# A new order for the work of an attention unit: scores, values, values' projection, then queries and keys

## The chip, the cores and the metric

The kernel runs on one core of a Trainium2 chip. The metric is the device time of one execution in microseconds (us), from the first to the last instruction and what lies around them. Each time is the median of the runs shown with it.

## What is computed

Input `x` is 32 x 256 tokens of 128 floats. Three residual stages follow one another:

```python
x = x + 0.5 * ffn(layernorm(x))          # 8 experts, top 2 of each token
x = x + attn(layernorm(x))
x = x + 0.5 * ffn(layernorm(x))          # the same experts

def attn(x):                             # one block; H = 16 heads of 64
    x = x + linear_attention(layernorm(x, ln1), Wq, Wk, Wv, Wo)
    h = layernorm(x, ln2)
    return x + gelu(h @ Wf1) @ Wf2

# linear attention, phi = elu + 1, causal (cumulative) over 256 tokens:
# num = Q @ cumsum(K V);  den = max(Q . cumsum(K), 1e-6);  out = (num / den) @ Wo
```

Matrices of a float32 product that must keep its precision are split into a high and a low part, and three products are added.

## The kernel before

`macaron_kernel` runs three phases in turn: `ffn_phase`, `attention_phase`, `ffn_phase`. Each phase is one block with a hand-written instruction list for each engine; engines meet only by semaphores, and each engine works off its own list in order. The order of the work is therefore the order in which the loops of `attention_phase` write it down.

`attention_phase` keeps `x` on the chip and goes over 32 sequences of 256 tokens (`NB`). A sequence is four units (`UNITS`), a unit four heads in two pairs (`cc`). Normalised tokens `z` are transposed into the one bank `slot_ps` and become `hT` (ScalarE), split into `hT_hi` and `hT_lo` (VectorE, `split_hT`). For a pair, `project_qk` (L918) makes queries and keys in the bank `proj_ps`: six matmuls on the full 128 x 128 array. ScalarE empties the bank with an exponential and a relu (`phi_parts`), VectorE joins the two to `qk` (`phi`, L1263). `scores` (L935) multiplies keys with queries in 64-row tiles into two of the four banks `s_ps`. VectorE multiplies them by the causal mask into `sc` (`mask_scores`, L1269); GpSimd adds two blocks of it (`sum_blocks`, L1162) for the denominators. `values` (L947) multiplies `sc` with `vals` in 64-column tiles into `num_ps`, `denominators` (L963) sums `sc` in 32-column tiles into `den_ps`, a quarter in each unit. `project_v` (L928) makes a quarter of the values, again on the full array and in `proj_ps`; ScalarE copies it.

What remains of a sequence ("the rest") is done while the next one's units run, through the one bank `slot_ps`: `broadcast` (L901) spreads the reciprocal denominators over the heads, four pieces, each used by VectorE's `weigh` on `num`; `output_product` (L909) multiplies by Wo; VectorE adds the residual (`a_nat`) and normalises it (`normalise("C")` into `an`, whose inverse deviation GpSimd makes in `inverse_std`); `an` is transposed, made `h2`, and `ffn_up`, GELU and `ffn_down` (L885, L893) close the sequence with an add into `x`. Before the change the rest of a sequence runs in the next sequence's iteration too, with `ffn_down` one iteration later; the first iteration works on zeros in place of a predecessor (GpSimd zeroes `gel`, `xa`, `num` and a part of `y` for it), and a tail after the loop does the last sequence's rest, with broadcasts and `ffn_up` spread over the free `s_ps` banks.

In a unit TensorE's order (from L1000 on) is: scores of pair 0, its query/key projection for two units on, a fill; scores of pair 1, the projection, a fill; `values`; `denominators`; `project_v`; a fill. The fills are the pieces of the rest.

## Time and profile before

| | us |
|---|---|
| median of 3 runs (2220.58 to 2222.28) | 2220.92 |
| the profiled execution: its own time | 2222.23 |
| the profiled execution: its span | 2219.8 |
| TensorE matmuls, busy | 1802.1 |
| TensorE weight loads, busy | 1413.5 |
| VectorE, busy | 1526.9 |
| ScalarE, busy | 1026.7 |
| GpSimd, busy | 948.6 |

How to read it: busy times are sums over the span, and the three phases have different limits. Matmuls are pipelined and a row's duration holds the way through the array too, so the step from one matmul's start to the next one's start tells what it occupies. In a timeline row an "xN" merges N neighbours of one line; a 32-bit product is two instructions. A bracket at the end of a row gives the idle time ahead of it and what ended it.

### The profile page before, as it was taken

To read this page: it belongs to the slowest core of one execution; us is meant where nothing else is said; L and a number is where in the kernel's file an instruction comes from. 1 tells how busy PE (TensorE), PEld (TensorE's weight loads), DVE (VectorE), ACT (ScalarE), POOL (GpSimd) and SP (SyncE) were. 2 spreads that over 40 slices of the span, in tenths; PEclk is the share of its full clock that TensorE was granted. 3 is DMA by queue.
4 is the path that set the end of the run, shared out by engine and by line. 5 is a ranking of instruction groups with operands and counts; after the bars stand their busy time and mean duration, and the time that the engine had idled before them with its cause. 6 is when DMAs were issued, how large, how long until landed. Compare 5 with 4: busy or idle time off the path is not lost. (4 is left out here: it accounts for less than half of the span.)

```text
span 2219.8 us, 36234 instructions
## 1 busy us (share of the span) xinstructions
PE 1802.1 (81%) x12619; PEld 1413.5 (64%) x12619; DVE 1526.9 (69%) x4255; ACT 1026.7 (46%) x1754; POOL 948.6 (43%) x1035
## 2 busy tenths in 40 slices
PE   4442999984999999999999999999984443999970
PEld 2332777763777777777777777777773332777750
DVE  6663777765777777777777777777756553777753
ACT  1211766652555455454554555545541111666650
POOL 5775455555232332232323323232214774455560
PEclk9999999996999999999999999999995555999995
DMA  5534577641000000000000000000000114666637
GB/s 160 181 125 170 205 249 241 227 142 45 6 11 6 11 11 6 11 6 11 11 6 10 11 6 11 1 1 1 1 1 27 49 48 168 213 221 223 229 135 230
DMA packets 89310, 190.29 MB, mean 86 GB/s; under 512 B 15869, under 2 KB 54442, under 8 KB 78122
## 3 DMA queue, kind: packets, MB, share of 16 engines
q1 hardware_dynamic: 60202, 141.68, 19.1%
q0 software_dynamic: 18176, 37.79, 5.0%
q10 hardware_dynamic: 10752, 8.52, 1.1%
q8 instruction: 101, 1.65, 0.3%
q14 instruction: 79, 0.65, 0.1%
HBM read 131.08 MB, written 56.85 MB: 85 GB/s over the span
## 5 line engine op out<-in xcount | busy, mean ns | idle before, releaser
L503 POOL DMA_INDIRECT expert_rows<-f_rows_out,f_dest x312 | 311.3, 998 | 291.6 <-DVE f_rows_out L722 218.6
L1273 DVE TENSOR_TENSOR at_sc<-at_s_ps,at_mask 128x384 f32<-128x384 f32 x516 | 262.7, 551 | 139.6 <-PE at_s_ps L944 134.2
L1087 ACT ACTIVATE at_exps<-at_proj_ps 128x512 f32<-128x512 f32 x258 | 153.5, 595 | 370.9 <-PE at_proj_ps L925 363.7
L1165 POOL TENSOR_TENSOR at_sc<-at_sc 128x512 f32<-128x512 f32 x129 | 177.2, 1373 | 306.3 <-DVE at_sc L1273 303.7
L435 ACT ACTIVATE f_hid<-f_up_ps,f_w 128x512 f32<-128x512 f32 x312 | 214.7, 688 | 171.0 <-PE f_up_ps L344 161.1
L497 POOL DMA_INDIRECT sent_rows<-f_xn,f_slot x256 | 250.4, 978 | 92.3 <-issue 74.7
L1267 DVE SCALAR_TENSOR_TENSOR at_qk<-at_exps,at_relus 128x512 f32<-128x512 f32 x260 | 208.8, 803 | 53.4 <-ACT at_relus L1088 53.4
L699 DVE TENSOR_TENSOR f_hid_lo<-f_hid,f_hid_hi 128x512 fp32r<-128x512 f32 x312 | 208.2, 689 | 14.4
L941 PE MATMUL at_s_ps<-at_qk 64*128 64x256 f32 x1032 | 181.8, 429 | 3.8 <-DVE at_sc L1273 2.7
L955 PE MATMUL at_num_ps<-at_sc,at_vals 128*64 128x256 f32 x1024 | 160.5, 392 | 0.0
L695 DVE CAST f_hid_hi<-f_hid 128x512 fp32r<-128x512 f32 x156 | 66.7, 428 | 132.5 <-ACT f_hid L435 131.2
L1088 ACT ACTIVATE at_relus<-at_proj_ps 128x512 f32<-128x512 f32 x258 | 152.7, 592 | 0.0
L278 PE MATMUL f_in_ps<-ident,f_xn 128*128 128x128 f32 x128 | 35.6, 433 | 131.0 <-DVE f_xn L538 131.0
L1092 ACT ACTIVATE at_vals<-at_proj_ps 128x512 f32<-128x512 f32 x128 | 76.4, 597 | 130.8 <-PE at_proj_ps L933 130.8
L354 PE MATMUL f_down_ps<-f_hid_hi,f_w 128*128 128x512 f32 x312 | 129.2, 414 | 0.0
L914 PE MATMUL at_slot_ps<-wo,at_num 128*128 128x128 f32 x1056 | 124.9, 277 | 2.1 <-DVE at_num L1280 2.1
L342 PE MATMUL f_up_ps<-f_eT_hi,f_w 128*128 128x512 f32 x312 | 124.6, 399 | 0.0
L343 PE MATMUL f_up_ps<-f_eT_lo,f_w 128*128 128x512 f32 x312 | 124.6, 399 | 0.0
L344 PE MATMUL f_up_ps<-f_eT_hi,f_w 128*128 128x512 f32 x312 | 124.5, 399 | 0.0
L914 PEld LDWEIGHTS at_slot_ps<-wo,at_num 128*128 128x128 f32 x1056 | 122.3, 194 | 2.2 <-issue 2.2
L355 PE MATMUL f_down_ps<-f_hid_lo,f_w 128*128 128x512 f32 x312 | 123.3, 395 | 0.0
L408 ACT ACTIVATE f_xT_hi<-f_in_ps 128x512 fp32r<-128x512 f32 x32 | 19.1, 597 | 225.2 <-PE f_in_ps L278 225.2
(263 smaller groups left out, 4626.1 us busy)
## 6 DMA issues: line engine op xcount, KB each, us to landing
f_w<-split_weights SPq DMA_DIRECT2D x78, 1028.0 KB, 5.0
f_got<-sent_rows SPq DMA_DIRECT2D x78, 264.0 KB, 4.7
split_weights<-f_split SPq DMA_DIRECT2D x8, 1024.0 KB, 4.5
at_taken<-expert_rows SPq DMA_DIRECT2D x64, 128.0 KB, 2.1
f_w<-expert_rows SPq DMA_DIRECT2D x32, 256.0 KB, 4.0
expert_rows<-f_rows_out,f_dest POOLq DMA_INDIRECT x312, 3.3
sent_rows<-f_pads ACTq DMA_DIRECT2D x16, 264.0 KB, 5.1
x<-in_L_attn_x SPq DMA_DIRECT2D x16, 256.0 KB, 4.1
```

Of the source, the lines that this page charges most:

```text
L435: A(hid[:, c, :], up_ps[n % 4][:, :], ACT.Silu, bias=w[:, i % RING_W, 4 * HID + c:4 * HID + c + 1].bitcast(FP32)).then_inc(s_silu, 1)
L497: g.indirect_dma_start(out=k.sent[:, :], out_offset=bass.IndirectOffsetOnAxis(slot[:, t * TQ + q, j:j + 1], 0), in_=xn[:, t % RING_XN, q, ...
L503: g.indirect_dma_start(out=k.back[:, :], out_offset=bass.IndirectOffsetOnAxis(dest[:, i % RING_DEST, q:q + 1], 0), in_=rows_out[:, i % RIN ...
L699: tt(hid_lo[:, n % HC, :], hid[:, n % HC, :], hid_hi[:, n % HC, :].bitcast(FP32), ALU.subtract).then_inc(s_lo, 1)
L914: last = mm(slot_ps[:, q * P:(q + 1) * P], num[:, par, c // 2, cols], k.wo[:, c, :], start=(c == 0), stop=(c == PAIRS - 1))
L941: mm(o[:, 0:BT], qk[r, i, 1, 0:P], qk[r, i, 0, :], start=True, stop=True)
L955: mm(o[r, :], vals[:, u // 2, 0, v], flat(s4[:, 0:2, :]), start=True, stop=False)
L1087: A(exps[:, c % 2, :], bank[:, :], ACT.Exp).then_inc(s_exp, 1)
L1088: A(relus[:, c % 2, :], bank[:, :], ACT.Relu).then_inc(s_proj_out, 1)
L1165: g.tensor_tensor(sc[:, par, :, 3, :], sc[:, par, :, 1, :], sc[:, par, :, 2, :], ALU.add).then_inc(s_sum, 1)
L1267: stt(full, exps[:, c % 2, :], 1.0, relus[:, c % 2, :], ALU.min, ALU.add).then_inc(s_phi, 1)
L1273: last = tt(flat(sc[:, par, 2 * cc + half, 0:3, :]), s_ps[2 * cc + half][:, 0:3 * P], flat(mask[:, :, :]), ALU.mult)
```

## The change

TensorE's order in a unit becomes: scores of both pairs, `values`, the values' projection, then both query/key projections (for three units on), all projections in two banks in turn (`proj_ps`, in place of one bank and `den_ps`). The denominators of a sequence are summed in one piece, between the two scores groups of the next sequence's first unit, into `num_ps`; the ring `sc` grows from two to six units to keep what they need. Broadcasts 0 and 1 stand in unit 0, 2 and 3 in unit 1. `z` and `an` are transposed in one piece in unit 3, ahead of `values`. `ffn_up(2)` moves to the next sequence's unit 0, `ffn_down` to unit 1. ScalarE writes `hT_hi` and `h2_hi` itself, in place of VectorE's casts. The loops run two iterations longer and leave out what has no predecessor or successor; the zeroing and the separate tail go. `num` uses memory of the raw weights. GpSimd clears the first phase's semaphores after sequence 0. The diff, cut to its core (the new loops of TensorE, ScalarE and VectorE are whole):

```diff
-        sc = sb("sc", [P, 2, 4, 4, P])
-        num = sb("num", [P, 2, UNITS, 2 * BT])
+        sc = sb("sc", [P, RING_SC, 4, 4, P])
+        head_sel_f = sc[:, RING_SC - 1, :, :, :].rearrange("p a b n -> p (a b n)")[:, 0:AH].rearrange("p (c h d) -> p c h d", c=PAIRS, h=2)
+        num = [k.raw1, k.raw2.rearrange("p a c n -> p a (c n)")]
...
-        proj_ps, num_ps, den_ps, slot_ps = ps("proj"), ps("num"), ps("den"), ps("slot")
+        proj_ps, num_ps, slot_ps = [ps(f"proj{i}") for i in range(2)], ps("num"), ps("slot")
...
-        fills_before = (0, 2, 5, 7)
-        first_banks = [proj_ps, s_ps[0], s_ps[1], s_ps[2]]
-        first_fills = [("qk", 0), ("qk", 1), ("v", 0), ("qk", 2), ("qk", 3), ("v", 1)]
+        LAST = UNITS * NB
+        first = [("qk", 0, 0), ("qk", 0, 1), ("v", 0, 0, 0), ("qk", 1, 0), ("qk", 1, 1), ("qk", 2, 0), ("qk", 2, 1), ("v", 0, 0, 1)]
+        def projected(g):
+            s, u = g // UNITS, g % UNITS
+            there = [("qk", g + 3, cc) for cc in range(2) if g + 3 < LAST]
+            ahead = s + (u + 2) // UNITS
+            return ([("v", ahead, ((u + 2) // 2) % 2, u % 2)] if ahead < NB else []) + there
+        number = {what: n for n, what in enumerate(first + [w for g in range(LAST) for w in projected(g)])}
+        def proj_bank(n):
+            return (proj_ps + s_ps)[n] if n < 6 else proj_ps[n % 2]
...
+        def fills(s):
+            return (["up2"] * has_down(s) + ["b0", "b1"] * has_rest(s) + ["down"] * has_down(s) + ["b2", "b3", "out"] * has_rest(s)
+                    + ["z_an"] * (has_z(s) or has_rest(s)) + ["up0"] * has_rest(s))
+        def fill(s, what):
+            return 3 + sum(len(fills(i)) for i in range(s)) + fills(s).index(what)
...
-            def transpose_slot(src, bank=slot_ps):
-                for q in range(BQ):
-                    last = nc.tensor.transpose(bank[:, q * P:(q + 1) * P], src(q), k.ident[:, :])
+            def transpose_slot(z_too=True, an_too=False):
+                for src, first_col in ([(z, 0)] if z_too else []) + ([(an, BT)] if an_too else []):
+                    for q in range(BQ):
+                        last = nc.tensor.transpose(slot_ps[:, first_col + q * P:first_col + (q + 1) * P], src[:, q, :], k.ident[:, :])
                 last.then_inc(s_slot, 1)
...
+            def project(what):
+                n = number[what]
+                bank = proj_bank(n)
+                if n >= 6:
+                    pe.wait_ge(s_proj_out, n - 5 if n < 8 else n - 1)
...
+            def scores(n):
+                pe.wait_ge(s_phi, n + 1)
+                if n >= 2:
+                    pe.wait_ge(s_masked, n - 1)
...
+            def denominators(s):
+                pe.wait_ge(s_sum, UNITS * (s + 1))
+                pe.wait_ge(s_num_out, UNITS * (s + 1))
+                for u in range(UNITS):
+                    for j in range(4):
+                        last = mm(num_ps[32 * j:32 * j + 32, 0:BT], den_sel[:, u, :], sc[:, (UNITS * s + u) % RING_SC, j, 0:4:3, :],
+                                  start=(u == 0), stop=(u == UNITS - 1))
                 last.then_inc(s_quad, 1)
...
+                    g = UNITS * s + u
+                    if g + 1 < LAST:
+                        scores(2 * (g + 1))
+                    if u == 0 and has_rest(s):
+                        denominators(s - 1)
+                    if g + 1 < LAST:
+                        scores(2 * (g + 1) + 1)
+                    if u == 0 and has_down(s):
+                        pe.wait_ge(s_gelu, 2 * (s - 2) + 1)
+                        ffn_up(2)
+                    if u == 3 and (has_z(s) or has_rest(s)):
+                        if has_z(s):
+                            pe.wait_ge(s_z, s + 3)
+                        if has_rest(s):
+                            pe.wait_ge(s_an, s)
+                        else:
+                            pe.wait_ge(s_hT_hi, 2)
+                        transpose_slot(has_z(s), has_rest(s))
+                    if u == 1 and has_down(s):
+                        pe.wait_ge(s_gelu, 2 * (s - 2) + 2)
+                        if has_rest(s):
+                            pe.wait_ge(s_o, 4 * (s - 1) + 2)
+                        ffn_down()
+                    if s < NB:
+                        pe.wait_ge(s_masked, 2 * g + 2)
+                        pe.wait_ge(s_num_out, g)
+                        if u == 0 and has_rest(s):
+                            pe.wait_ge(s_den, s)
+                        if u % 2 == 0:
+                            pe.wait_ge(s_proj_out, number["v", s, u // 2, 1] + 1)
+                        values(g)
+                    if u == 2 and has_rest(s):
+                        pe.wait_ge(s_o, 4 * (s - 1) + 4)
+                        output_product((s - 1) % 2)
+                    v = ("v", s + (u + 2) // UNITS, ((u + 2) // 2) % 2, u % 2)
+                    if v in number and s < NB:
+                        project(v)
+                    if u == 0 and has_rest(s):
+                        pe.wait_ge(s_rparts, s)
+                        if has_down(s):
+                            pe.wait_ge(s_gelu, 2 * (s - 2) + 2)
+                        else:
+                            pe.wait_ge(s_hT_hi, s + 2)
+                        broadcast(0)
+                    if u == 1 and has_rest(s):
+                        if has_down(s):
+                            pe.wait_ge(s_x, s - 1)
+                        else:
+                            pe.wait_ge(s_o, 4 * (s - 1) + 2)
+                        broadcast(2)
+                    if ("qk", g + 3, 0) in number:
+                        project(("qk", g + 3, 0))
+                    if u == 3 and has_rest(s):
+                        pe.wait_ge(s_h2_lo, s)
+                        if has_z(s):
+                            pe.wait_ge(s_hT_hi, s + 3)
                         ffn_up(0)
+                    if ("qk", g + 3, 1) in number:
+                        project(("qk", g + 3, 1))
+                    if u == 0 and has_rest(s):
+                        pe.wait_ge(s_o, 4 * (s - 1) + 1)
+                        broadcast(1)
+                    if u == 1 and has_rest(s):
+                        pe.wait_ge(s_o, 4 * (s - 1) + 3)
                         broadcast(3)
...
+            def z_out(i):
+                if i >= 1:
+                    act.wait_ge(s_hT_lo, i)
+                affine(hT[:, :], ROW_G1, slot_ps[:, 0:BT], s_hT)
+                affine(hT_hi[:, i % 2, :], ROW_G1, slot_ps[:, 0:BT], s_hT_hi)
...
+                    g = UNITS * s + u
+                    if u == 0 and has_down(s):
+                        gelu(s, "up2", 2)
                         A(warm[:, 0:1], k.minus_half[:, 0:1], ACT.Exp)
+                    if u == 3 and (has_z(s) or has_rest(s)):
+                        act.wait_ge(s_slot, fill(s, "z_an"))
+                        if has_rest(s):
+                            affine(h2[:, :], ROW_G2, slot_ps[:, BT:2 * BT], s_h2)
+                            affine(h2_hi[:, :], ROW_G2, slot_ps[:, BT:2 * BT], s_h2_hi)
+                        if has_z(s):
+                            z_out(s + 2)
+                    if s < NB:
+                        act.wait_ge(s_num, g + 1)
+                        A(num[s % 2][:, u, :], num_ps[:, :], ACT.Copy).then_inc(s_num_out, 1)
+                        for what in projected(g):
+                            out_of(what)
+                    if u == 3 and has_rest(s):
+                        A(warm[:, 1:2], k.minus_half[:, 0:1], ACT.Gelu)
+                        gelu(s, "up0", 0)
...
+                    g = UNITS * s + u
+                    if u == 3 and rest:
+                        normalise("C", s, lambda q: an[:, q, :], lambda q: a_nat[:, q, :], s_an)
+                    if ("qk", g + 2, 1) in number:
+                        phi(2 * (g + 2) + 1)
+                    if g + 1 < LAST:
+                        mask_scores(2 * (g + 1))
+                    if u == 0 and ahead:
+                        dve.wait_ge(s_added, s + 3)
+                        stats("A", lambda q: k.x[:, xc(s + 2, q)])
+                    if u == 0 and rest:
+                        dve.wait_ge(s_quad, s)
+                        ts(den[:, :], num_ps[:, 0:BT], EPS_DEN, None, ALU.max).then_inc(s_den, 1)
+                        dve.wait_ge(s_den, s)
                         v.reciprocal(rden[:, :], den[:, :]).then_inc(s_rden, 1)
+                        dve.wait_ge(s_rden, s)
                         v.tensor_copy(rden_hi[:, :], rden[:, :]).then_inc(s_rhi, 1)
+                        dve.wait_ge(s_rhi, s)
                         split_rden()
+                    if g + 1 < LAST:
+                        mask_scores(2 * (g + 1) + 1)
+                    if u == 0 and rest:
+                        weigh(s, 0)
+                    if u == 1 and down:
+                        dve.wait_ge(s_slot, fill(s, "down"))
+                        dve.wait_ge(s_xa, s - 1)
                         tt(k.x[:, xc(s - 2)], slot_ps[:, 0:BT], flat(xa[:, :, :]), ALU.add).then_inc(s_x, 1)
+                    if u == 1 and ahead:
                         normalise("A", s + 3, lambda q: y[:, (s + 2) % NRING, q, :], lambda q: k.x[:, xc(s + 2, q)], s_y)
                         dve.wait_ge(s_y, s + 3)
                         stats("B", lambda q: y[:, (s + 2) % NRING, q, :])
+                    if u == 1 and rest:
+                        weigh(s, 2)
+                    if u == 2 and ahead:
+                        normalise("B", s + 3, lambda q: z[:, q, :], lambda q: y[:, (s + 2) % NRING, q, :], s_z)
+                    if u == 2 and rest:
+                        dve.wait_ge(s_slot, fill(s, "out"))
+                        tt(flat(a_nat[:, :, :]), slot_ps[:, 0:BT], flat(y[:, (s - 1) % NRING, :, :]), ALU.add).then_inc(s_a, 1)
+                        dve.wait_ge(s_a, s)
+                        stats("C", lambda q: a_nat[:, q, :])
+                    if u == 3 and rest:
+                        dve.wait_ge(s_h2, s)
+                        dve.wait_ge(s_h2_hi, s)
+                        tt(h2_lo[:, :], h2[:, :], h2_hi[:, :].bitcast(FP32), ALU.subtract).then_inc(s_h2_lo, 1)
+                    if u == 3 and ahead:
+                        hT_low(s + 2)
+                    if u == 2 and rest:
+                        dve.wait_ge(s_st["C"], s)
+                        aggregate("C")
+                    if ("qk", g + 3, 0) in number:
+                        phi(2 * (g + 3))
+                    if u == 0 and ahead:
+                        dve.wait_ge(s_st["A"], s + 3)
+                        aggregate("A")
+                    if u == 0 and rest:
+                        weigh(s, 1)
+                    if u == 1 and ahead:
                         dve.wait_ge(s_st["B"], s + 3)
                         aggregate("B")
+                    if u == 1 and rest:
+                        weigh(s, 3)
+                    if u == 2 and rest:
+                        tt(flat(xa[:, :, :]), flat(a_nat[:, :, :]), k.x[:, xc(s - 1)], ALU.add).then_inc(s_xa, 1)
...
```

## Rows read from the trace of the kernel before

**Rows 1.** The page: granted TensorE clock in 40 slices of the span, in tenths.

```profile
PEclk9999999996999999999999999999995555999995
```

**Rows 2.** The stretch of one sequence: length, busy us (instructions) by engine, PEclk, DMA.

```profile
560.36:594.72 34.36, 34.17 (x294) 26.77 (x293) 26.06 (x58) 18.00 (x31) 10.37 (x13) 1.00 0.03 10
```

**Rows 3.** TensorE's timeline, one unit: start us, us, line, count.

```profile
800.92 3.73 PE L914 MATMUL at_slot_ps<-wo,at_num 128*128 128x128 f32 x32
804.59 0.70 PE L941 MATMUL at_s_ps<-at_qk 64*128 64x256 f32 x4
805.12 0.39 PE L944 MATMUL at_s_ps<-at_qk 64*128 64x128 f32 x4
805.44 0.39 PE L923 MATMUL at_proj_ps<-at_hT_hi,at_wq_hi 128*128 128x256 f32 x1
805.66 0.28 PE L924 MATMUL at_proj_ps<-at_hT_lo,at_wq_hi 128*128 128x256 f32 x1
...
806.14 0.28 PE L925 MATMUL at_proj_ps<-at_hT_hi,at_wk_lo 128*128 128x256 f32 x1
806.35 0.65 PE L955 MATMUL at_num_ps<-at_sc,at_vals 128*64 128x256 f32 x4
806.83 0.39 PE L960 MATMUL at_num_ps<-at_sc,at_vals 128*64 128x128 f32 x4
807.05 0.60 PE L955 MATMUL at_num_ps<-at_sc,at_vals 128*64 128x256 f32 x4
807.48 0.39 PE L960 MATMUL at_num_ps<-at_sc,at_vals 128*64 128x128 f32 x4
807.80 0.64 PE L966 MATMUL at_den_ps<-at_sc,at_den_sel 128*32 128x256 f32 x8
808.37 0.50 PE L931 MATMUL at_proj_ps<-at_wv_hi,at_hT_hi 128*128 128x512 f32 x1
808.70 0.39 PE L932 MATMUL at_proj_ps<-at_wv_hi,at_hT_lo 128*128 128x512 f32 x1
...
809.16 0.38 PE L882 MATMUL at_slot_ps<-ident,at_z 128*128 128x128 f32 x2
```

**Rows 4.** The timeline in the prologue: two scores groups back to back.

```profile
536.15 0.39 PE L944 MATMUL at_s_ps<-at_qk 64*128 64x128 f32 x4
...
536.37 0.60 PE L941 MATMUL at_s_ps<-at_qk 64*128 64x256 f32 x4
...
536.81 0.39 PE L944 MATMUL at_s_ps<-at_qk 64*128 64x128 f32 x4
```

**Rows 5.** Who waited for whom, 800 to 1200 us: total us, times, longest.

```profile
PEld at_proj_ps L923 <- ACT at_relus L1088: 6.6, 23, 0.3
```

**Rows 6.** VectorE's timeline in the tail, around the last output product.

```profile
1654.01 0.42 DVE L1417 TENSOR_TENSOR at_a_nat<-at_slot_ps,at_y 128x256 f32<-128x256 f32 x1 [5.62 <-PE at_slot_ps L914]
...
1656.32 0.60 DVE L1248 TENSOR_SCALAR at_an<-at_a_nat,at_mv_C,at_rs_C 128x128 f32<-128x128 f32 x2 [1.09 <-POOL at_rs_C L1160]
```

**Rows 7.** The timeline: emptying a query/key bank, then `phi`.

```profile
801.12 0.60 ACT L1087 ACTIVATE at_exps<-at_proj_ps 128x512 f32<-128x512 f32 x1 [1.40 <-PE at_proj_ps L925]
...
802.24 0.69 DVE L1267 SCALAR_TENSOR_TENSOR at_qk<-at_exps,at_relus 128x512 f32<-128x512 f32 x1 [0.92 <-ACT at_relus L1088]
```

**Rows 8.** The timeline: the reciprocal of the denominators.

```profile
816.97 1.75 DVE L1347 RECIPROCAL at_rden<-at_den 128x256 f32<-128x256 f32 x1
```

**Rows 9.** The timeline at the stage's two ends.

```profile
522.50 4.47 DVE L1253 CAST at_hT_hi<-at_hT 128x256 fp32r<-128x256 f32 x1 [0.24 <-ACT at_hT L1097]
...
539.93 1.23 PE L941 MATMUL at_s_ps<-at_qk 64*128 64x256 f32 x4 [2.73 <-DVE at_sc L1273]
...
1666.03 0.42 DVE L1430 TENSOR_TENSOR x<-at_slot_ps,at_xa 128x256 f32<-128x256 f32 x1 [7.22 <-PE at_slot_ps L898]
```

**Rows 10.** The timeline: `sum_blocks` and the normalising of `an` beside it.

```profile
809.42 1.27 POOL L1165 TENSOR_TENSOR at_sc<-at_sc 128x512 f32<-128x512 f32 x1
...
809.49 1.54 DVE L1248 TENSOR_SCALAR at_an<-at_a_nat,at_mv_C,at_rs_C 128x128 f32<-128x128 f32 x2 [0.86 <-POOL at_rs_C L1160]
```

More of the change, by code:

```diff
@@ L913, in output_product @@
                         cols = slice((c % 2) * BT + q * P, (c % 2) * BT + (q + 1) * P)
-                        last = mm(slot_ps[:, q * P:(q + 1) * P], num[:, par, c // 2, cols], k.wo[:, c, :],
+                        last = mm(slot_ps[:, q * P:(q + 1) * P], num[par][:, c // 2, cols], k.wo[:, c, :],
                                   start=(c == 0), stop=(c == PAIRS - 1))
                 last.then_inc(s_slot, 1)
-            def project_qk(c, b, bank):
-                w = slice(c * P, (c + 1) * P)
-                for i, (hi, lo) in enumerate(((wq_hi, wq_lo), (wk_hi, wk_lo))):
-                    o = bank[:, i * BT:(i + 1) * BT]
-                    mm(o, hi[:, w], hT_hi[:, b, :], start=True, stop=False)
-                    mm(o, hi[:, w], hT_lo[:, b, :], start=False, stop=False)
-                    last = mm(o, lo[:, w], hT_hi[:, b, :], start=False, stop=True)
-                last.then_inc(s_proj, 1)
@@ L958, in values @@
                         v = slice(h * DH, (h + 1) * DH)
-                        r, s4 = slice(half * DH, (half + 1) * DH), sc[:, u % 2, 2 * cc + half, :, :]
+                        r, s4 = slice(half * DH, (half + 1) * DH), sc[:, g % RING_SC, 2 * cc + half, :, :]
                         last = mm(o[r, P:BT], vals[:, u // 2, 1, v], s4[:, 2, :], start=False, stop=True)
                 last.then_inc(s_num, 1)
-            def denominators(u):
-                for j in range(4):
-                    last = mm(den_ps[32 * j:32 * j + 32, 0:BT], den_sel[:, u, :], sc[:, u % 2, j, 0:4:3, :],
-                              start=(u == 0), stop=(u == UNITS - 1))
+            def denominators(s):
[5 more added lines that the diff above has]
+                                  start=(u == 0), stop=(u == UNITS - 1))
@@ L1061, in _ @@
-            pe.wait_ge(s_gelu, 2 * NB + 2)
-            ffn_down()
-            pe.wait_ge(s_rparts, NB + 1)
-            pe.wait_ge(s_masked, 8 * NB + 2)
-            for i in range(UNITS):
-                broadcast(i, s_ps[i])
-            pe.wait_ge(s_x, NB + 1)
-            pe.wait_ge(s_o, 4 * NB + 4)
-            output_product(1)
-            pe.wait_ge(s_an, NB + 1)
-            transpose_slot(lambda q: an[:, q, :])
-            pe.wait_ge(s_h2_lo, NB + 1)
-            ffn_up(0, s_ps[0])
@@ L1330, in _ @@
             v.tensor_reduce(low_rows[:, :], low_rows_4[:, :], AXIS_X, ALU.add).then_inc(s_low_rows, 1)
-            dve.wait_ge(s_zero, 4)
             dve.wait_ge(s_head_sel, 1)
             dve.wait_ge(s_low_rows, 1)
-            for s in range(NB):
+            for s in range(NB + 2):
+                ahead, rest, down = has_z(s), has_rest(s), has_down(s)
                 for u in range(UNITS):
-                    fill = FILLS * s + fills_before[u] + 2
-                    proj = 12 * s + 3 * u + len(first_fills)
-                    if u == 0:
-                        dve.wait_ge(s_quad, 4 * s + 1)
-                        ts(den[:, :], den_ps[:, 0:BT], EPS_DEN, None, ALU.max).then_inc(s_den, 1)
-                    dve.wait_ge(s_quad, 4 * s + u + 1)
-                    if u == 0:
-                        dve.wait_ge(s_den, s + 1)
+                    g = UNITS * s + u
[12 more added lines that the diff above has]
+                        dve.wait_ge(s_den, s)
@@ L1405, in _ @@
-            dve.wait_ge(s_den, NB + 1)
-            v.reciprocal(rden[:, :], den[:, :]).then_inc(s_rden, 1)
-            dve.wait_ge(s_rden, NB + 1)
-            v.tensor_copy(rden_hi[:, :], rden[:, :]).then_inc(s_rhi, 1)
-            dve.wait_ge(s_rhi, NB + 1)
-            split_rden()
-            dve.wait_ge(s_slot, n + 1)
-            dve.wait_ge(s_xa, NB + 1)
-            tt(k.x[:, xc(NB - 2)], slot_ps[:, 0:BT], flat(xa[:, :, :]), ALU.add).then_inc(s_x, 1)
-            for i in range(UNITS):
-                weigh(i, n + 2 + i, 4 * NB, 1, s_ps[i])
```

370 lines of the change are left out of this document (115 added, 255 removed).

## The prediction

> **What bounds the kernel now.** I read the page first, the slices of the span: TensorE's granted clock is at nine tenths or more from the first slice to the thirtieth, the attention stage among them, but for one slice at its start [rows 1]. Then the stretch table, cut at one `output_product` and the next: a sequence takes 34.36 us, TensorE is busy 34.17 of them, VectorE 26.06, ScalarE 18.00, GpSimd 10.37 [rows 2]. A later output product starts at 800.92 [rows 3], seven times 34.36 after that at 560.36, so the loop of 32 is one period, bound by TensorE. A busy TensorE may still be badly used, so the third view is its timeline over one unit, start to start [rows 3].
>
> There each group of matmuls pays at its borders. A scores group (64-row tiles) spends 0.53 us from its first line to L944 and 0.32 from there to the next group [rows 3]; where two scores groups stand back to back, in the prologue, the same steps take 0.44 and 0.22 [rows 4]. After scores the first query/key matmul takes 0.22, the later ones 0.12 (0.48 for four); the last one before `values` 0.21 [rows 3]. Inside `values` (64-column tiles) L955 and L960 take 0.43 and 0.22, at the borders 0.48 and 0.32; the first value-projection matmul after denominators takes 0.33, its successors 0.23 [rows 3]. So a change of tile shape costs 0.1 on each side: full array to scores 0.2, scores to full 0.2, full to `values` 0.14, `values` to denominators and on to the full array 0.1 each at the neighbours and 0.14 inside the denominators (0.57 for a stream of about 0.43). A group that follows one of the same shape pays nothing, though it too stands behind a semaphore.
>
> **The change, part by part.**
>
> *Fewer shape changes.* Per unit, before: full, scores, full, scores, full, values, denominators, full. That is 0.2 x 4 + 0.14 + 0.34 = 1.28 us; four units 5.1, and 0.2 more where `ffn_up` splits values from denominators: 5.3. After: scores twice, values, then value projection and queries/keys in one run: 0.2 (in) + 0.2 (scores to values) + 0.2 (out) = 0.6, four units 2.4. In units 0, 1 and 3 a fill on the full array (`ffn_up(2)`, `ffn_down`, the transposes) sits between scores and values: 0.34 instead of 0.2, 0.4 in all. The denominators between the two scores groups of unit 0 are two more changes, 0.4. Sum 3.2; saved 2.1. Three of these borders (scores to values, scores to denominators and back) no row shows; they lie between 0 and 0.4 each, as one change by way of the full array costs, and I take 0.2, the usual change: plus or minus 0.5 a sequence. No matmul of the steady loop goes: the denominators are the same 16 in one piece, the streams are unchanged.
>
> *The old waits.* Twice a sequence a query/key group finds `proj` not yet emptied: 6.6 us of load waits in 400 us [rows 5], 11.6 sequences, so 0.57 each, of which some 0.3 reaches the matmuls. Two projection banks remove that. TensorE's floor is then 34.36 - 2.1 - 0.3 = 32.0.
>
> *New waits.* I walked one sequence through all queues in the new order, by the durations of the rows; TensorE's units come to 8.8, 7.8, 8.8 and 6.6 us. Three places are late or tight.
> (a) Unit 3 transposes `z` and `an` in one piece, before `values`. From the read of the output product to the end of normalising `an` it is 2.91 us (1654.01 to 1656.92), and the transposes follow at once [rows 6]. In unit 2 the product ends 2.2 us before the unit does and the two scores of unit 3 add 1.5, so `an` alone would be in time. But VectorE's queue has `phi` of the first query/key group and `xa` ahead of `normalise C`: that group ends 0.8 before unit 2 does, ScalarE needs some 0.2 + 1.1 before `phi` (801.12 to 802.24) [rows 7], then `phi` 0.65, `xa` 0.4, normalise 0.6. `an` is there 2.25 us into unit 3, wanted at 1.5: TensorE idles 0.75.
> (b) Unit 0: `den` is read, then reciprocal 1.75 [rows 8], its two splits, the second mask, `weigh(0)`: done 8.3 us into the unit, where `broadcast(1)` comes up at 8.4. No wait, and no slack. `weigh(1)` ends 1.75 into unit 1, where `ffn_down` is wanted at 1.5: 0.3.
> (c) Small ones (`ffn_up(0)` behind `h2_lo`, GpSimd's `add_back` beside `phi`): 0.1.
> Together 1.1: a period of 33.1, 1.26 below today's.
>
> *What costs nothing.* `hT_hi` and `h2_hi` move from VectorE's casts to ScalarE (about 1.1 us a sequence); it has 16 us to spare [rows 2], and in unit 3 `qk1` still finds its bank emptied. The two activation-table loads a sequence stay two: the second GELU of a sequence runs next to the first of its pair, across the boundary. Scores ring of six: a slot is reused a unit after its denominators. GpSimd: `sum_blocks` now stands ahead of the `inverse_std` of its unit; each of those is wanted a unit or 1 us later, and it is busy 10.4 of 34. SP's queue and its loads of `taken` are untouched. If VectorE lost its 6 us of cover, each of these would show in (a) or (b).
>
> *The ends.* GpSimd's zeroing of `gel`, `xa`, `num`, `y` goes, and with it a cast of `hT` that took 4.47 us beside it [rows 9]; but two more query/key groups, 1.1 each on ScalarE, come ahead of the second `hT`, so I take 2 of those 4.5 us (bounds 0 and 4.5): the loop starts at 538, not 539.9 [rows 9]. The first sequence has no work of a predecessor (output product 3.7 [rows 3], feed-forward down half that, two ups, broadcasts, denominators: 10.5 us): 32 - 10.5 + 3 for a start at half clock, 25 with rounding. The second lacks up and down: 30. Then 29 at 33.1 = 960. The last sequence's first two units, without projections in the second: 15.4. Its tail (values of the last unit, all of the rest, down) is a chain of latencies; the same stretch before, from unit 2 of the last sequence (560.36 + 31 x 34.36, less 1.7 for the scores and projection ahead of the output product: 1623.9 [rows 2]) to the last add, took 42.6 [rows 9]. The old tail put its four broadcasts into four free banks; the new one hands one bank round, which costs some 3, and shorter last units give that back: 43, between 40 and 47. Sum 538 + 25 + 30 + 960 + 15.4 + 43 = 1611; before it was 1666.45 [rows 9]. Gain 55 us. GpSimd clears the first stage's semaphores after sequence 0 instead of in the old tail; no row shows its length; at worst it delays one `normalise A` of sequence 1, once, and I take nothing for it. The profiled execution took 2222.2 us, 1.3 above the median of the runs; 2222.2 - 55 - 1.3 = 2166.
>
> **A rule weighed.** An `an` normalise that ran beside `sum_blocks` took 1.54 us for its pair, 0.60 alone [rows 10, 6]. The Trainium skill, SBUF — State Buffer, section "Who interferes with whom", says that a VectorE instruction with two SBUF inputs contends with a GpSimd instruction that reads SBUF, and that whichever issues first holds the shared port for its whole length. By that rule, the trace agrees, the first rival below has a mechanism.
>
> **The rivals.**
> *Port collisions.* In every unit `sum_blocks` (1.27 us [rows 10]) is released by the second mask, and the new order puts `h2_lo`, `normalise A`, `normalise B` right behind that mask. I expect `h2_lo` to start first and the normalises to have slack. If GpSimd wins, `ffn_up(0)` is 0.9 late: period 34.0, gain 29: 2192. For: the pair in rows 10. Against: `h2_lo` waits for nothing else then.
> *Cover holds.* `an` is in time and unit 1 waits for nothing: period 32.0, gain 87: 2134. For: I count queue delays at their longest. Against: (a) is a plain order in VectorE's queue.
> *The borders are not the shape's.* If each group pays 0.1 for being a new accumulation, the new order saves only the waits: period 34.3, gain 20 from the ends: 2201. Against: back-to-back scores, and value projection to transposes (two matmuls in 0.46), pay none [rows 3, 4].
> *Slower.* The joint transposes make the next sequence's `z` wait for this sequence's `an`. If the wait in unit 3 came to 2.65 us rather than 0.75, the gain of 55 would be gone, as every us more costs 29; at 3.4 it gives 2243. It would take `normalise C` behind a late `inverse_std` or a stretched `phi` as well. Against: the whole path from product to `an` is 2.91.
>
> **How the numbers follow.** Forecast 0.63 (own range 2148 to 2184: the unseen borders and 0.2 of waits), cover holds 0.17, collisions 0.10, borders not saved 0.05, slower 0.05. The range takes in the first three whole: 2128 to 2198. A measurement of this kernel tells 0.2% from no change: faster 0.94, same 0.01, slower 0.05.
>
> **What would show it.** Right: period 33 us between output products; 0.65 from one scores group to the next; no 0.32 after L944 when scores follow; TensorE idle before the `z`/`an` transposes by VectorE's `an`, near 0.75, and before `ffn_down` by `weigh`, near 0.3; first output product some 42 us after the loop's start. Wrong: a first matmul of 0.22 within the run of projections; TensorE waiting for masks or `phi`; a wait before `values` for `den`; a tail beyond 50 us.

## The result and the profile after

The changed kernel takes **2166.06 us** (median of 8 runs, 2164.03 to 2168.91) against 2221.18 for the kernel before beside it: a ratio of 0.9752, 95% interval 0.9742 to 0.9763. The forecast was 2166. The sum came out; its largest terms, the period and the tail, did not, and the misses cancelled. The experiments take them apart.

The page's clock row and the stretch from one `output_product` to the next (length, busy us and instructions of PE, PEld, DVE, ACT, POOL, then PEclk, DMA), beside [rows 1, 2]:

```profile
PEclk9999999996999999999999999999965556999995
...
811.88:844.65 32.77, 32.29 (x294) 26.73 (x292) 26.68 (x56) 18.73 (x34) 9.58 (x12) 1.00 0.03 9
```

The period fell from 34.36 to 32.77 (32.76 to 32.82 in the twenty that follow); 33.1 was forecast. The matmuls are the same 294 and the clock is at its upper level in both (1.00 is 2.4 GHz, 0.50 is 1.2, a mean between them a stretch with both), so the 1.59 us are borders and waits: a border is what the first and the last lines of a group take above its inner ones, a wait makes a step longer still. TensorE's timeline of the changed kernel, beside [rows 3, 4] (start us, us, line, count):

```profile
802.25 0.39 PE L985 MATMUL at_s_ps<-at_qk 64*128 64x128 f32 x4
802.74 2.02 PE L929 MATMUL at_slot_ps<-wf,at_gel 128*128 128x128 f32 x16
...
808.92 0.70 PE L982 MATMUL at_s_ps<-at_qk 64*128 64x256 f32 x4
809.45 0.39 PE L985 MATMUL at_s_ps<-at_qk 64*128 64x128 f32 x4
809.67 0.60 PE L982 MATMUL at_s_ps<-at_qk 64*128 64x256 f32 x4
810.11 0.39 PE L985 MATMUL at_s_ps<-at_qk 64*128 64x128 f32 x4
810.43 0.65 PE L997 MATMUL at_num_ps<-at_sc,at_vals 128*64 128x256 f32 x4
810.91 0.39 PE L1002 MATMUL at_num_ps<-at_sc,at_vals 128*64 128x128 f32 x4
...
816.84 0.28 PE L965 MATMUL at_proj_ps<-at_hT_hi,at_wk_lo 128*128 128x256 f32 x1
817.10 0.39 PE L963 MATMUL at_proj_ps<-at_hT_hi,at_wq_hi 128*128 128x256 f32 x1
817.32 0.28 PE L964 MATMUL at_proj_ps<-at_hT_lo,at_wq_hi 128*128 128x256 f32 x1
...
818.00 0.70 PE L982 MATMUL at_s_ps<-at_qk 64*128 64x256 f32 x4
...
819.19 0.39 PE L985 MATMUL at_s_ps<-at_qk 64*128 64x128 f32 x4
819.96 0.41 PE L913 MATMUL at_slot_ps<-ident,at_z 128*128 128x128 f32 x2 [0.38 <-DVE at_an L1258]
```

Two scores groups now stand 0.75 apart, start to start (the prediction's sign was 0.65, which leaves out the 0.1 that the first one pays on coming from another shape); the 0.32 comes only after the second, and `values` starts with 0.48. The waits show as steps that are too long. The transposes come 0.77 after the last scores line instead of 0.32: **0.45** (forecast 0.75). `ffn_down` comes 0.49 after its scores: **0.17** (0.3). And in unit 2 the second query/key group, in the middle of a run that pays 0.12 a step, takes 0.26 and 0.22: **0.25**, with 0.16 in the same place of unit 0. That last pair, 0.41, was forecast to be gone, and a first matmul of 0.22 within the run is one of the prediction's signs of being wrong. Together 1.03 against 1.1. VectorE ahead of the transposes:

```profile
816.73 0.25 DVE L1252 BATCH_NORM_AGGREGATE at_mv_C<-at_stats_C 128x2 f32<-128x6 f32 x2
818.27 0.69 DVE L1275 SCALAR_TENSOR_TENSOR at_qk<-at_exps,at_relus 128x512 f32<-128x512 f32 x1 [1.29 <-ACT at_relus L1114]
818.88 0.42 DVE L1410 TENSOR_TENSOR at_xa<-at_a_nat,x 128x256 f32<-128x256 f32 x1
819.21 0.60 DVE L1258 TENSOR_SCALAR at_an<-at_a_nat,at_mv_C,at_rs_C 128x128 f32<-128x128 f32 x2
```

This is the queue of (a): `phi` waits 1.29 us for ScalarE, and `xa` and `normalise C` stand behind it.

The stretches of the ends (same columns): the first sequence, the second, the last one's first two units, and the tail from the scores of its unit 2 to the last `x` add:

```profile
538.93:563.61 24.68, 24.68 (x191) 19.43 (x191) 16.77 (x36) 12.86 (x24) 8.37 (x9) 0.90 0.01 1
563.61:595.43 31.82, 29.84 (x272) 24.18 (x271) 26.31 (x55) 15.04 (x29) 9.99 (x14) 1.00 0.03 10
...
1545.81:1562.07 16.26, 15.48 (x147) 11.96 (x145) 11.54 (x20) 9.38 (x16) 2.56 (x2) 1.00 0.01 2
1562.07:1611.13 49.06, 33.38 (x213) 27.15 (x212) 14.19 (x33) 11.45 (x18) 3.23 (x5) 0.77 0.00 1
```

| term of the sum | forecast | measured | difference |
|---|---|---|---|
| start of the loop | 538 | 538.9 | +0.9 |
| first sequence | 25 | 24.7 | -0.3 |
| second sequence | 30 | 31.8 | +1.8 |
| 29 periods | 960 (33.1) | 950.4 (32.77) | -9.6 |
| last sequence, units 0 and 1 | 15.4 | 16.3 | +0.9 |
| tail | 43 (40 to 47) | 49.1 | +6.1 |
| end of the stage | 1611 | 1611.1 | 0 |

The tail lies outside its bounds. Of the second sequence's 1.8 us, 1.4 is one wait: `broadcast(3)` of unit 1 waits for VectorE's `weigh` to read the one slot bank, 1.53 us after the last projection matmul (577.38 to 578.91) instead of 0.12. The first output product starts 43.4 us after the loop (582.30), where the sign said some 42.

### The profile page after: what moved, and what is told of

The parts are those of the page before. It is cut to its first block and busy times, and to the rows that moved or that the text cites. A ratio compares the mean times of both kernels' runs of the same rounds, so it can differ in the third digit from the quotient of the medians.

```text
span 2164.8 us, 36059 instructions
## 1 busy us (share of the span) xinstructions
PE 1730.0 (80%) x12483; PEld 1398.5 (65%) x12483; DVE 1517.6 (70%) x4134; ACT 1041.8 (48%) x1833; POOL 913.7 (42%) x1020
## 3 DMA queue, kind: packets, MB, share of 16 engines
q1 hardware_dynamic: 60202, 141.68, 19.4%
## 5 line engine op out<-in xcount | busy, mean ns | idle before, releaser
L1178 POOL TENSOR_TENSOR at_sc<-at_sc 128x512 f32<-128x512 f32 x128 | 168.5, 1316 | 496.3 <-DVE at_sc L1283 496.3
L1275 DVE SCALAR_TENSOR_TENSOR at_qk<-at_exps,at_relus 128x512 f32<-128x512 f32 x256 | 192.2, 751 | 146.1 <-ACT at_relus L1114 145.8
L1283 DVE TENSOR_TENSOR at_sc<-at_s_ps,at_mask 128x384 f32<-128x384 f32 x512 | 251.8, 550 | 1.2 <-PE at_s_ps L985 1.2
L982 PE MATMUL at_s_ps<-at_qk 64*128 64x256 f32 x1024 | 171.1, 411 | 6.7 <-issue 5.6
L1158 ACT ACTIVATE raw<-at_num_ps 128x512 f32<-128x512 f32 x128 | 76.2, 596 | 207.6 <-PE at_num_ps L1002 207.6
L945 PE MATMUL at_slot_ps<-wo,raw 128*128 128x128 f32 x1024 | 124.4, 280 | 0.8 <-DVE raw L1291 0.8
```

The lines of the kernel that those rows point to most:

```text
L982: mm(o[:, 0:BT], qk[r, i, 1, 0:P], qk[r, i, 0, :], start=True, stop=True)
L1178: g.tensor_tensor(sc[:, n % RING_SC, :, 3, :], sc[:, n % RING_SC, :, 1, :], sc[:, n % RING_SC, :, 2, :], ALU.add).then_inc(s_sum, 1)
L1275: stt(full, exps[:, p % 2, :], 1.0, relus[:, p % 2, :], ALU.min, ALU.add).then_inc(s_phi, 1)
L1283: last = tt(flat(sc[:, (n // 2) % RING_SC, 2 * (n % 2) + half, 0:3, :]), s_ps[2 * (n % 2) + half][:, 0:3 * P], flat(mask[:, :, :]), ALU.mult)
```

## The experiments

Each starts from the changed kernel unless it says otherwise. The diffs are shortened. All times are medians; ratios, with their 95% intervals, are to the kernel before.

**v_between: are the borders the shape's?**

```diff
 # unit u, TensorE (ScalarE empties v first)
 scores(2 * (g + 1))
 if u == 0 and has_rest(s):
     denominators(s - 1)
+project(v)
 scores(2 * (g + 1) + 1)
 ...
 values(g)
-project(v)
```

> Changed kernel, with one edit: each unit's value projection stands between its two scores groups (in unit 0 right after the denominators) instead of behind the values; ScalarE empties it first in its unit. Theory (a change of tile shape costs time): units 1 to 3 pay two more changes of 0.2 us each, unit 0 some 0.2, so 1.4 us of borders a sequence. The value projection now also covers TensorE's waits of the changed kernel (0.45 us before the z/an transposes, 0.17 before ffn_down, 0.41 for projection banks, 1.03 in all, from its timeline), so the period goes from 32.77 to between 33.1 (all covered) and 34.2 (none): 2178 us if all are covered, up to 2211; and the first matmul after each scores group shows the 0.2 that it doesn't show now. Rival (what looked like a price of the shape belongs to a new accumulation or a semaphore): no border is added and the waits are covered, period 31.8, some 2134 us.

Measured: 2181.95 us (0.982, 0.9806 to 0.9833), period 33.22. Its timeline in unit 3:

```profile
721.75 0.70 PE L982 MATMUL at_s_ps<-at_qk 64*128 64x256 f32 x4
722.29 0.39 PE L985 MATMUL at_s_ps<-at_qk 64*128 64x128 f32 x4
722.61 0.50 PE L969 MATMUL at_proj_ps<-at_wv_hi,at_hT_hi 128*128 128x512 f32 x1
...
723.51 0.70 PE L982 MATMUL at_s_ps<-at_qk 64*128 64x256 f32 x4
...
724.36 0.44 PE L913 MATMUL at_slot_ps<-ident,at_z 128*128 128x128 f32 x2
```

First scores to transposes take 2.61 us. Without the value projection they take 1.51 (818.00 to 819.19, and 0.32), and three of its matmuls in a run 0.70 (0.23 each): 0.40 more for two changes of shape, as forecast. All three waits are covered here, the transposes follow at 0.31, and yet the kernel is 16 us slower. The rival (2134) falls: the order of the groups is what the change gains by. This edit does not tell the tile's shape from another difference, as scores take two instructions a product and the value projection one; den_first below does.

**xa_later, out_after_v, one_bank: whose are the waits?**

```diff
 # xa_later (VectorE)
-if u == 2 and rest:
+if u == 3 and rest:
     tt(xa, a_nat, x, ALU.add)
 # out_after_v (TensorE, unit 2)
-output_product((s - 1) % 2)
 project(v)
+output_product((s - 1) % 2)
 # one_bank
-return (proj_ps + s_ps)[n] if n < 6 else proj_ps[n % 2]
+return (proj_ps + s_ps)[n] if n < 6 else proj_ps[n % 2 if n < 8 else 0]
-    pe.wait_ge(s_proj_out, n - 5 if n < 8 else n - 1)
+    pe.wait_ge(s_proj_out, n - 5 if n < 8 else n)
```

> Changed kernel, with one edit: VectorE adds xa at the end of unit 3 instead of unit 2, so that it is not queued ahead of normalise C. Theory (the wait of 0.45 us before the z/an transposes is VectorE's queue): the wait falls by the 0.38 that xa takes, to 0.05 or 0.1; 31 sequences, 12 us: 2154 us. Rival (the path from output product through GpSimd's rs_C ends last, and xa only fills a wait): the wait stays at 0.4 or more, and the time at 2166 us.

Measured: 2155.91 us (0.9702, 0.9689 to 0.9716), period 32.46. `normalise C` now follows `phi` directly, and the transposes come 0.44 after the last scores line (720.53 to 720.97) instead of 0.77. The queue was most of the wait; 0.12 of 0.45 are left.

```profile
719.61 0.69 DVE L1275 SCALAR_TENSOR_TENSOR at_qk<-at_exps,at_relus 128x512 f32<-128x512 f32 x1 [1.29 <-ACT at_relus L1114]
720.22 0.60 DVE L1258 TENSOR_SCALAR at_an<-at_a_nat,at_mv_C,at_rs_C 128x128 f32<-128x128 f32 x2
```

> Changed kernel, with one edit: in unit 2 the output product (3.67 us) follows the value projection instead of preceding it. Theory (the second query/key group of unit 2 waits 0.25 us for the bank that the value projection filled two groups earlier, as two banks don't cover ScalarE's emptying of it): the output product covers that, the 0.25 goes, 32 times: 8 us, 2158 us. Rival (normalise C is set by the output product): the product ends 0.7 us later in the unit, the transposes' wait grows by as much as the bank's wait shrinks, or by more: 2166 us or up to 2180.

Measured: 2166.62 us (0.9751, 0.9737 to 0.9764), period 32.80: the rival's time, but not its reason. The bank wait is gone (the second query/key group follows the first at 0.12), and the transposes are late by 0.69:

```profile
721.58 0.39 PE L985 MATMUL at_s_ps<-at_qk 64*128 64x128 f32 x4
722.59 0.41 PE L913 MATMUL at_slot_ps<-ident,at_z 128*128 128x128 f32 x2 [0.62 <-DVE at_an L1258]
```

`phi` starts 0.52 after unit 3's first scores do, where it was 0.27 (818.00 to 818.27). It is tied to the end of the first query/key group, the transposes to the end of the second; the bank wait between the two had been giving `phi` a quarter of a us. GpSimd's `rs_C`, the end of the path from the output product, was there at 721.37, and `an` started at 721.86, right behind `xa`. So it is `phi` again, and the 0.69 is nearly the 0.75 that the prediction gave to (a), which it had walked without that bank wait.

> Changed kernel, with one edit: all projections of the loop go through one of the two projection banks, and each waits until ScalarE has emptied the one before. Theory (the changed order, which puts value projection and queries and keys in one run, lives on the second bank): a query/key group is emptied some 1.35 us after its end, a value projection some 0.9; four pairs of v and qk0 (two with a broadcast between) and three of qk0 and qk1 without ffn_up between wait for it, 2.7 and 4.0 us a sequence, less the 0.4 of bank waits that are there now: some 6.3 us, period 39.1, 2366 us, slower than the kernel before. Rival (the second bank matters as little as the 0.3 us a sequence at which the prediction took it): 2166 to 2180 us.

Measured: 2443.46 us (1.0994, 1.0977 to 1.101): slower than the kernel before, and than the 2366 expected. The period is 40.38 in 12 of 29 sequences; 11 take 41.9 and 6 take 43.5, with a mean granted clock of 0.96 and 0.92 instead of 1.00. Waits of 500 us (total, times, longest; 12 sequences):

```profile
PE at_proj_ps L963 <- ACT at_relus L1114: 48.0, 48, 1.2
PE at_proj_ps L963 <- ACT at_vals L1117: 29.1, 48, 0.7
```

That is 4.0 and 2.4 us a sequence, 6.4 in all, about the price expected, and the shortest period is longer by 7.6. A wait costs more than the idle time that is recorded for it: in unit 2 the first query/key group starts 1.09 us after the value projection's last line (727.44 to 728.53) instead of 0.24, and its first matmul takes 0.22 instead of 0.12, so 0.95 for a recorded 0.69. Eight times 0.26 are 2.1; with the 1.03 of waits of the changed kernel off, which are covered here or among these, 6.4 + 2.1 - 1.0 = 7.5. The sequences at a lower clock add 1.25 us in the mean, 36 of the 277 us by which this run is the slower one. The new order cannot do without the second bank, and even with it 0.41 us are left.

**den_first: one border less, and the chain of `den` earlier**

```diff
 # TensorE, unit 0; VectorE reads and inverts den ahead of its first mask
+denominators(s - 1)
 scores(2 * (g + 1))
-denominators(s - 1)
 scores(2 * (g + 1) + 1)
```

> Changed kernel, with one edit: in unit 0 the denominators stand ahead of both scores groups instead of between them, and VectorE reads and inverts them ahead of the first mask. Theory (borders cost by tile shape): the scores groups stand back to back, one change of shape fewer (0.15 to 0.2 us), and den is inverted some 2 us earlier, so that weigh(1) is done before ffn_down comes up (0.17 us): the period falls by 0.3 to 0.4 from 32.77, 11 us, 2155 us. Rival (the borders are not the shape's): only the 0.17 goes, 5 us, 2161 us. Second rival (VectorE's first mask, now behind a reciprocal of 1.75 us, holds up the scores or the values of unit 1): 2166 us or more.

Measured: 2162.75 us (0.9738, 0.9724 to 0.9751), period 32.60. The medians of the two kernels are 3.3 us apart and their intervals overlap; the period tells them apart. The 0.17 a sequence look like the first rival's, and are not. From the unit's first matmul to `ffn_up(2)` it is 3.37 us (726.36 to 729.73) where it was 3.57 (824.98 to 828.55), so the border went at 0.20. Scores and denominators both take two instructions a product, so what went here is a change of tile shape alone. The wait before `ffn_down` stayed, 0.50 after the last scores line:

```profile
736.22 0.39 PE L985 MATMUL at_s_ps<-at_qk 64*128 64x128 f32 x4
736.72 2.02 PE L929 MATMUL at_slot_ps<-wf,at_gel 128*128 128x128 f32 x16
```

VectorE's rows say why: `weigh(1)` has another `phi` ahead of it, which waits for ScalarE.

```profile
735.16 0.69 DVE L1275 SCALAR_TENSOR_TENSOR at_qk<-at_exps,at_relus 128x512 f32<-128x512 f32 x1 [1.08 <-ACT at_relus L1114]
735.77 0.24 DVE L1252 BATCH_NORM_AGGREGATE at_mv_A<-at_stats_A 128x2 f32<-128x6 f32 x2
735.92 0.65 DVE L1291 TENSOR_TENSOR raw<-raw,at_slot_ps 128x512 f32<-128x512 f32 x1
```

**tail_banks, tail_new: where the tail's 6 us went**

```diff
 # tail_banks, s == NB
-broadcast(0) ... broadcast(3)   # one by one through slot_ps, about ffn_down
+for i in range(UNITS):
+    broadcast(i, s_ps[i])
 # tail_new, besides
+values(LAST - 1) ahead of the transposes of an, denominators(NB - 1) behind them
+output_product(1, num_ps); ffn_down()
+ffn_up(0, proj_ps[0]); ffn_up(2, proj_ps[1])
```

> Changed kernel, with one edit: after the last sequence the four broadcasts go into the four banks of the scores, one behind the other, as the kernel before did, instead of through the one slot bank; the x add of the last but one sequence follows the fourth weigh. From the scores of unit 2 of the last sequence to the end of the last x add the changed kernel takes 49.1 us, where 43 were forecast, with some 3 for the handed bank. Theory (that price was about right, and the rest of the miss lies elsewhere): the output product starts some 3 us sooner than the 9.2 us after the first broadcast that it takes now, the stretch comes to 46, the time to 2163 us. Rival (the handed bank is the whole miss): the stretch comes to 43, 2160 us.

Measured: 2159.9 us (0.9724, 0.9709 to 0.9739); the stretch is 41.35, below both. The changed kernel first, from the start of the output product of sequence 30 to the transposes, to the first broadcast, to the last output product, to its transposes, to the end; then tail_banks:

```profile
1565.03:1571.96 6.93, 3.83 (x34) 3.64 (x32) 2.07 (x8) 0.60 (x1) 2.25 (x3) 0.93 0.00 0
1571.96:1582.49 10.53, 8.24 (x63) 5.16 (x63) 3.38 (x5) 5.67 (x9) 0.00 (x0) 0.72 0.00 0
1582.49:1591.67 9.18, 5.45 (x25) 4.47 (x25) 3.18 (x5) 0.00 (x0) 0.00 (x0) 0.81 0.01 2
1591.67:1600.14 8.47, 5.38 (x32) 5.19 (x33) 2.07 (x8) 0.00 (x0) 0.97 (x2) 0.81 0.00 0
1600.14:1611.13 10.99, 7.52 (x30) 6.40 (x30) 0.85 (x2) 5.18 (x8) 0.00 (x0) 0.57 0.00 0
```

```profile
1567.52:1574.46 6.94, 3.84 (x34) 3.65 (x33) 2.07 (x8) 0.60 (x1) 2.25 (x3) 1.00 0.00 0
1574.46:1582.55 8.09, 5.63 (x62) 3.67 (x63) 3.38 (x5) 5.67 (x9) 0.00 (x0) 1.00 0.00 0
1582.55:1587.77 5.22, 4.61 (x25) 4.45 (x25) 2.90 (x5) 0.00 (x0) 0.00 (x0) 0.67 0.00 0
1587.77:1594.67 6.90, 3.81 (x33) 3.62 (x33) 2.07 (x8) 0.00 (x0) 0.97 (x2) 0.92 0.01 2
1594.67:1605.91 11.24, 7.76 (x30) 6.48 (x30) 0.85 (x2) 5.19 (x8) 0.00 (x0) 0.50 0.00 0
```

The third rows hold the edit: 9.18 to 5.22, so the handed bank costs 3.96 by these two traces. Five more runs keep the changed kernel's tail on TensorE (v_between, xa_later, out_after_v, one_bank, den_first); there this stretch takes 9.16 to 10.37 us at granted clocks of 0.81 to 0.53, so the price is 4 to 5 us, not "some 3". The second and fourth rows hold no edited work and give another 4.0: TensorE's granted clock is 0.72 and 0.81 in one and 1.00 and 0.92 in the other, and the output product takes 5.38 us instead of 3.81. The second row's part is no gain of the edit: in the five other runs the same stretch takes 8.09 to 10.50 us, at 1.00 to 0.72. The fourth takes 8.38 to 9.43 there, never as little as 6.90; whether the edit helped its clock stays open. All five stretches together take 45.0 to 47.1 us in those runs and 46.1 in the changed kernel, so that the tail's miss is not one trace's.

> Changed kernel, with a new tail and nothing else: the values of the last unit stand ahead of the transposes of an, its denominators right behind these (not a unit later), the four broadcasts go into the banks of the scores, the output product into the numerators' bank, so that it doesn't wait for ffn_down, and both ffn_up of the last sequence into the two projection banks. Theory (the 6 us by which the tail was missed are waits in a chain, and not work): the last output product starts at the end of the four weighs, 1581.5 instead of 1591.7, and ffn_down no longer waits for the first GELU; the stretch falls from 49.1 to some 37 us, the time to 2154 us. Rival (the tail's length is TensorE's work at half clock, 5.4 us for an output product that takes 3.7 elsewhere): the stretch stays above 44 and the time above 2161 us.

Measured: 2151.71 us (0.969, 0.9677 to 0.9703), with a stretch of 32.64 at a mean clock of 0.95, where 37 was expected: the last output product starts 18.5 us into the stretch (19.4 expected) and takes 4.12, not 5.38. The tail was a chain of waits; with fewer of them the granted clock was higher as well.

```profile
1561.17:1593.81 32.64, 24.60 (x213) 20.89 (x212) 13.85 (x33) 7.11 (x12) 3.14 (x5) 0.95 0.00 1
```

**all_edits, weigh_first, weigh_out: the pieces together**

```diff
 # all_edits: den_first, tail_new, and (VectorE)
-if u == 3 and rest: normalise("C", ...)
 if u == 2 and rest:
     aggregate("C")
+    normalise("C", ...)
 # weigh_first: all_edits, and
+if u == 0 and rest: weigh(s, 1)
 phi(2 * (g + 3))
 if u == 0 and ahead: aggregate("A")
-if u == 0 and rest: weigh(s, 1)
 # weigh_out: weigh_first with out_after_v
```

> Changed kernel, with the denominators ahead of both scores, the new tail, and VectorE's normalise C moved from unit 3 to unit 2, right behind its aggregate, so that it stands ahead of the query/key phi and of xa. Theory (the three gains lie in different places and add up): no wait before the z/an transposes (0.45 us less, against 0.31 when xa alone was moved), 0.3 to 0.4 us less at the denominators, so a period of some 31.95 instead of 32.77, 25 us over 31 sequences, and 12 us in the tail: 2129 us. Rival (the phi that now stands behind normalise C is late, and the scores of the third unit on wait for it): the period stays near 32.5, 2145 us.

Measured: 2133.01 us (0.9612, 0.9599 to 0.9625), period 32.20, tail 32.55. The wait for `an` is gone, the transposes come 0.32 after the scores; the 0.57 are its 0.4 and the border's 0.2. Forecast was 0.82: the 0.17 before `ffn_down`, which den_first had not removed either, is still there.

> The kernel with three edits (all_edits), with one more: in unit 0 VectorE does weigh(1) ahead of the query/key phi and aggregate A instead of behind them. Theory (the 0.17 us that TensorE waits before ffn_down are not the chain from the reciprocal, which den_first moved by some 0.3 us without changing the wait, but VectorE's queue: phi waits 1.1 us for ScalarE and stands ahead of weigh(1)): the wait goes, the period falls from 32.20 to 32.03, 5 us, 2128 us. Rival (broadcast(1) comes too late for any order): the wait stays, 2133 us.

Measured: **2129.41 us** (0.9584, 0.9571 to 0.9598), period 32.02. `ffn_down` follows its scores at 0.32 (731.74 to 732.06): the wait was VectorE's order.

> As weigh_first, and in unit 2 the output product follows the value projection, as in out_after_v. There the bank wait of 0.25 us went and the wait before the z/an transposes grew by as much. Theory (that wait was phi's, which is tied to the end of the first query/key group; with normalise C ahead of phi the next later thing is GpSimd's rs_C behind the output product, whose result would be there some 0.1 us after TensorE comes to the transposes): the bank wait goes and a wait of 0.1 to 0.2 comes, the period falls by another 0.05 to 0.15, 2124 us. Rival (the output product sets an by itself, so that every us by which it moves is lost): the same time as weigh_first, 2128 us, or up to 2135.

Measured: 2136.72 us (0.9616, 0.9603 to 0.9629), period 32.25: the theory missed, and the time lies 1.7 us above the rival's upper end. The bank wait is gone and the transposes wait 0.25 (0.1 to 0.2 was expected), for `an` behind GpSimd's `rs_C`, as said. What both left out is the rest of that queue: `phi` and the steps behind `an` move too. Waits of 500 us:

```profile
PEld at_slot_ps L939 <- DVE at_rden_parts L1304: 3.5, 15, 0.3
PE at_slot_ps L915 <- DVE at_an L1294: 2.7, 15, 0.2
PEld at_slot_ps L921 <- DVE at_h_lo L1426: 2.0, 12, 0.2
```

Two of these waits are new, both of weight loads. By the matmuls' starts the one before `ffn_up(0)` costs 0.20 (two steps of 0.22 instead of 0.12, from 721.43 on) and the one before `broadcast(0)` 0.05 (0.28 for 0.23). The step is a loss of 7 us.

## Why the prediction came out, and where it did not

*Borders: right in the main.* 0.2 a change held in v_between (0.40 for two) and in den_first (0.20 for one, of shape alone). The unseen ones were sized at 0.2 and measured 0.15 (`values` after scores: 0.32 for 0.22 and 0.48 for 0.43) and 0.34 for the two about the denominators (0.10 ahead of them, 825.51 to 825.83; 0.15 inside, 1.87 us against four times 0.43; 0.09 in the first line behind, 0.53 for 0.44), inside their bounds. The floor without waits is 32.77 - 1.03 = 31.74, not 32.0; of the 0.26, 0.04 is rounding (34.36 - 2.1 - 0.3 is 31.96), the two unseen borders explain 0.1, and the rest is not resolved. One border is not of shape, against the prediction's rule that a group pays nothing behind one of its own shape: the first projection matmul behind the output product takes 0.32 for 0.23 (815.47 to 815.79), and 0.20 for 0.12 in v_between, though both stand on the full array. The output product takes two instructions a product and the projections one; whether that is the reason was not tried.

*"Two projection banks remove that": failed.* 0.41 us a sequence are left. In unit 2 (0.25) value projection, first and second query/key group follow each other, and the second bank gives ScalarE only one group's 0.71 us to empty a bank. The step had the old order in mind, where other work stood between the groups. In unit 0 (0.16) `broadcast(0)` stands between, as in unit 1 `broadcast(2)`, and there ScalarE comes late: a table load and the copy of `num` are ahead of its copy of the values, which starts 0.59 after the projection's last line (831.46 to 832.05). In unit 1 that is 0.43 (806.71 to 807.14), and TensorE does not wait.

```profile
830.17 1.28 ACT L1148 ACT_TABLE_LOAD   x1
...
831.58 0.58 ACT L1158 ACTIVATE raw<-at_num_ps 128x512 f32<-128x512 f32 x1
832.05 0.59 ACT L1117 ACTIVATE at_vals<-at_proj_ps 128x512 f32<-128x512 f32 x1
```

So the table loads, which the prediction lists under what costs nothing, stand ahead of one of the two waits; no run moves them.

*(a), mechanism right, size 0.45 for 0.75.* VectorE's queue it is (xa_later, all_edits). The size is unit 2's miss above seen from the other side: with the bank wait taken away, out_after_v shows 0.69. Two errors of one origin, 0.25 too little and 0.30 too much.

*(b), size 0.17 for 0.3, and the cause not as walked.* The prediction had `weigh(1)` late at the end of the chain from the reciprocal; den_first brings the reciprocal 1.1 us forward in the unit (2.46 us after its first matmul instead of 3.60) but `weigh(0)` only 0.1, without effect on the wait; weigh_first puts `weigh(1)` ahead of `phi` and the wait goes.

*The tail: failed.* 49.1 for 43, beyond the bound of 47. The handed bank was mis-sized (4 to 5 for 3), "shorter last units give that back" did not happen, and the old tail's 42.6 was taken over with its clock, 0.88 in the mean, where the new one ran at 0.77.

*The ends together.* The prediction gave 40 of the 55 us to the period and 15 to the ends. In the same accounting the period gave 32 x 1.59 = 51 and the ends 4. The total was right by cancelling, and that was luck.

*Collisions: did not decide.* `h2_lo` went first and took 0.42 us, as expected. `hT_lo`, right behind it, takes 1.45 beside `sum_blocks` (822.59 beside 822.35), with slack. By the rule of the Trainium skill, SBUF — State Buffer, section "Who interferes with whom", the one that comes second pays, and this trace agrees; in weigh_out it is the other way about (last section). The clearing of the first stage's semaphores shows no stall: from 538 to 597 us no recorded wait is for GpSimd.

## What to carry to other kernels

Where TensorE is full, count the changes of tile shape in its program order: each cost about 0.1 us on either side here, and putting like beside like gained more than the waits that the new order brought. When groups move closer together, ask of each buffer how long its reader has now, not how long it had. And when a chain of latencies is taken over from a trace, take its clock as one of the terms: in a tail that stops and starts, that term moved one and the same stretch by 2.4 us from run to run.

## What was not expected of the hardware

*The clock in the tail.* After the same 3.1 us without matmuls the changed kernel's next stretch had a granted clock of 0.72 and tail_banks' 1.00, though TensorE's program is the same up to there. In the five other runs with that tail it is 0.72, 0.82 three times, and 1.00, and the run with 1.00 (out_after_v) has 0.53 in the stretch behind. What decides it was not found; the stretch takes 8.09 us at 1.00 and 10.53 at 0.72.

*Which of two neighbours pays.* In weigh_out `hT_lo` runs 0.42 us and `sum_blocks` beside it 1.73, where the changed kernel has 1.45 and 1.39. `hT_lo` is the later of the two in both. In both `sum_blocks` starts some 0.17 us after `h2_lo`; `hT_lo` starts 0.33 after it there (721.18 to 721.51), within its 0.42, and 0.41 here (822.18 to 822.59). Whether a tenth of a us decides who pays 1 us was not tried.
